# The expert stage without its padding turn, and a fill of the pipeline in an order of its own

### What is the reference?

```python
# x: (32, 256, 256) = 32 batches of 256 tokens, D = 256; 16 heads of 16; 8 experts of inner size 512, top 2
x = x + attention(x * (1 + gate))          # rope on q, k, v and (inverse) on the output; softmax
                                           # gate = sigmoid(silu(cond @ W1.T + b1) @ W2.T + b2)
h = gated_recurrence(x, cond)              # sigmoid gates, cumulative log and cumulative sum over the tokens
...
logits = h @ gate_w                        # (8192, 8); softmax, the two largest, renormalised: combine
for e in range(8):
    out = out + (silu(h @ gate_proj_w[e]) * (h @ up_proj_w[e]) @ down_proj_w[e]) * combine[:, e:e + 1]
return x + out
```

### What does the change do?

The number of turns goes from 136 to 135: 7 are peeled and 128 run in loops; TensorE's loop has 64 turns in its body and runs twice. Three memsets go from VectorE to GpSimd, with a semaphore of their own (areas_set). For batch 0 alone, VectorE rotates keys and queries, with a fixed order of the splits between ScalarE and VectorE, and ScalarE's queue stores and loads the queries. ScalarE's order in the first two steps that have keys is written out.

```diff
...
-NBLK = -(-BLOCKS // XBUF) * XBUF
+NBLK = BLOCKS
+FIRST_BLOCKS = NBLK % XBUF or XBUF
...
         GATE_CONSTS, CONSTS = 16 * 2, 16 * len(SETUP_LOADS[2:])
...
-        SETUP_DONE = 7
+        SETUP_DONE, AREAS_SET = 4, 3
...
-            def turn(i, base):
-                for k in range(XBUF):
+            def turn(i, base, n):
+                for k in range(n):
                     body(*(Batch(i, base + k - s, NBLK, XBUF) for s in stages))
-            turn(None, 0)
-            with eng.Fori(0, NBLK // XBUF - 1) as i:
-                turn(i, XBUF)
-            if max(stages):
-                turn(None, NBLK)
+            turn(None, 0, FIRST_BLOCKS)
+            with eng.Fori(0, (NBLK - FIRST_BLOCKS) // XBUF) as i:
+                turn(i, FIRST_BLOCKS, XBUF)
+            turn(None, NBLK, max(stages))
...
 
...
             def store_queries(b):
-                if b.there:
+                if b.there and b.has(1):
...
...
             def load_queries(b):
-                if b.there:
+                if b.there and b.has(1):
...
                 row = sp.value_load(row_tab[0:1, bass.ds(n.index, 1)], min_val=0, max_val=PAD_ROW)
...
             def rope_q(b):
-                if b.there:
+                if b.there and b.has(1):
...
             def rope_k(b):
-                if b.there:
+                if b.there and b.has(1):
...
                 with_total(n("gates"))
                 rope_values(n("g_v"))
+            pool.memset(v_aug.rearrange("p a g k -> p (a g) k")[:, :, HD:], 1.0).then_inc(areas_set, 1)
+            pool.wait_ge(areas_set, 1)
+            pool.memset(hrow[:], 0.0).then_inc(areas_set, 1)
+            pool.wait_ge(areas_set, 2)
+            pool.memset(k_rows[SPLIT_ROWS:SCORE_ROWS], -1.0).then_inc(areas_set, 1)
+            pool.wait_ge(areas_set, AREAS_SET)
...
 
...
...
             act.wait_ge(setup_done, SETUP_DONE)
-            all_steps(act, step, until=DRAIN)
+            first, second = Batch(None, 0), Batch(None, 1)
+
+            def first_batch():
+                key(first)
+                query(first)
+                scaled_inputs(second)
+                high_part(first, k_rope, k_split, g_k, k_stored, a_k0)
+                middle_part(first, k_rest, k_split, v_k1, a_k1)
+                high_part(first, q_rope, q_split, g_q, q_stored, a_q0)
+                middle_part(first, q_rest, q_split, v_q1, a_q1)
+                key(second)
+                query(second)
+                act.wait_ge(v_q.sem, v_q.of(first))
+                act.dma_start(q_parts.rearrange("x p t -> p x t"),
+                              q_split[:].rearrange("p c (a t) -> p (c a) t", a=2)).then_inc(q_stored.sems[0], 16)
+                act.wait_ge(q_stored.sems[0], q_stored.of(first))
+                qv = q_parts.rearrange("x (i h) t -> (x i) (h t)", h=NH)
+                row = 0
+                for parts in (3, 2, 1):
+                    n = parts * HD
+                    act.dma_start(q_rows[row:row + n, 0].rearrange("p h t -> p (h t)"), qv[0:n, :]).then_inc(q_loaded.sems[0], 16)
+                    row += n
+
+            def second_batch(s):
+                n = s.batch
+                high_part(n("ck0"), k_rope, k_split, g_k, k_stored, a_k0)
+                high_part(n("cq0"), q_rope, q_split, g_q, q_stored, a_q0)
+                middle_part(n("ck1"), k_rest, k_split, v_k1, a_k1)
+                middle_part(n("cq1"), q_rest, q_split, v_q1, a_q1)
+                scaled_inputs(n("y"))
+
+            def step_of_fill(s):
+                if s.i is None and s.offset == STAGES["a_k"]:
+                    first_batch()
+                elif s.i is None and s.offset == STAGES["a_k"] + 1:
+                    second_batch(s)
+                else:
+                    step(s)
+
+            all_steps(act, step_of_fill, until=DRAIN)
...
                 outputs(last(0), 2)
...
             v.memset(eps_sb[:], EPS).then_inc(setup_done, 1)
-            v.memset(v_aug.rearrange("p a g k -> p (a g) k")[:, :, HD:], 1.0).then_inc(setup_done, 1)
-            v.memset(k_rows[SPLIT_ROWS:SCORE_ROWS], -1.0).then_inc(setup_done, 1)
             v.memset(lc[:, :, 0:1], 0.0).then_inc(setup_done, 1)
-            v.memset(hrow[:], 0.0).then_inc(setup_done, 1)
...
             v.tensor_scalar(g1[:], g1[:], 1.0, None, ALU.add).then_inc(setup_done, 1)
+            v.wait_ge(areas_set, AREAS_SET)
             v.wait_ge(setup_done, SETUP_DONE)
...
                 row_max(n("rm4"), 4)
                 take_ranks(n("ranks"))
                 row_max(n("rm5"), 5)
-                first_rest(n("sk1"), k_rope, k_split, k_rest, a_k0, v_k1)
+                if n("sk1").has(1):
+                    first_rest(n("sk1"), k_rope, k_split, k_rest, a_k0, v_k1)
...
-                first_rest(n("sq1"), q_rope, q_split, q_rest, a_q0, v_q1)
...
                 scaled_info(n("hm"))
...
+            def first_rope(x, to, ready, done):
+                v.wait_ge(ready.sem, ready.of(Batch(None, 0)))
+                tt(t1[:], x, rqk[:, 0], ALU.mult).then_inc(v_steps, 1)
+                tt(t2[:], x, rqk[:, 1], ALU.mult).then_inc(v_steps, 1)
+                v.wait_ge(v_steps, steps.up(2))
+                tt(to[:, 0:NT], t1[:, 0:NT], t1[:, NT:], ALU.subtract).then_inc(v_steps, 1)
+                tt(to[:, NT:], t2[:, 0:NT], t2[:, NT:], ALU.add).then_inc(done.sem, 1)
+                v.wait_ge(v_steps, steps.up(1))
+
+            def first_batch():
+                b = Batch(None, 0)
+                v.wait_ge(consts_in, CONSTS)
+                first_rope(k_lin[:], k_rope, a_k, g_k)
+                first_rest(b, k_rope, k_split, k_rest, a_k0, v_k1)
+                first_rope(q_lin[:], q_rope, a_q, g_q)
+                last_rest(b, k_rest, k_split, a_k1, v_k)
+                first_rest(b, q_rope, q_split, q_rest, a_q0, v_q1)
+                last_rest(b, q_rest, q_split, a_q1, v_q)
+
+            first_batch()
             all_steps(v, step, [(steps, V_STEPS * UNROLL)], DRAIN)
...
             def last_rope_outputs():
...
                     if u == 0:
+                        if not b.has(1):
+                            pe_.wait_ge(areas_set, AREAS_SET)
                         pe_.wait_ge(max_loaded.sems[b.par], max_loaded.of(b))
...
                     last.then_inc(f_y.sem, 1)
 
-            per_loop = 2 * XBUF
-            for k in range(XBUF):
-                ffn(*(Batch(None, k - n, NBLK, XBUF) for n in range(3)), k == XBUF - 1)
-            with pe_.Fori(0, (NBLK - XBUF) // per_loop) as i:
+            per_loop = 8 * XBUF
+            for k in range(FIRST_BLOCKS):
+                ffn(*(Batch(None, k - n, NBLK, XBUF) for n in range(3)), k == FIRST_BLOCKS - 1)
+            with pe_.Fori(0, (NBLK - FIRST_BLOCKS) // per_loop) as i:
                 for k in range(per_loop):
-                    ffn(*(Batch(i, XBUF + k - n, NBLK, XBUF, per_loop) for n in range(3)), k == per_loop - 1)
+                    ffn(*(Batch(i, FIRST_BLOCKS + k - n, NBLK, XBUF, per_loop) for n in range(3)), k == per_loop - 1)
             for k in range(2):
                 ffn(*(Batch(None, NBLK + k - n, NBLK, XBUF) for n in range(3)), False)
```

More of the change, by code:

```diff
@@ L307, in build @@
         gate_in, consts_in = sem("gate_in"), sem("consts_in")
+        areas_set = sem("areas_set")
         setup_done = sem("setup_done")
@@ L627, in load_block @@
                 sp.dma_start(xb[:, n.par], sorted_rows[bass.ds(row, P), :]).then_inc(xb_in.sems[n.par], 16)
-            for k in range(XBUF):
-                load_block(Batch(None, k, NBLK, XBUF))
-            with sp.Fori(0, NBLK // XBUF - 1) as i:
-                for k in range(XBUF):
-                    load_block(Batch(i, XBUF + k, NBLK, XBUF))
-            for k in range(XBUF):
-                sp.wait_ge(added.sems[k], 16 * NBLK // XBUF)
+            ahead = FIRST_BLOCKS + XBUF
+            for k in range(ahead):
+                load_block(Batch(None, k, NBLK, XBUF))
+            with sp.Fori(0, (NBLK - ahead) // XBUF) as i:
+                for k in range(XBUF):
+                    load_block(Batch(i, ahead + k, NBLK, XBUF))
+            for k in range(XBUF):
+                sp.wait_ge(added.sems[k], 16 * len(range(k, NBLK, XBUF)))
         @block.gpsimd
@@ L760, in add_block @@
                     in_=ysb[:, n.par % 2], in_offset=None, compute_op=ALU.add).then_inc(added.sems[n.par], 16)
-            for k in range(XBUF):
+            for k in range(FIRST_BLOCKS):
                 add_block(Batch(None, k, NBLK, XBUF))
-            with pool.Fori(0, NBLK // XBUF - 1) as i:
+            with pool.Fori(0, (NBLK - FIRST_BLOCKS) // XBUF) as i:
                 for k in range(XBUF):
-                    add_block(Batch(i, XBUF + k, NBLK, XBUF))
+                    add_block(Batch(i, FIRST_BLOCKS + k, NBLK, XBUF))
         @block.scalar
@@ L922, in hidden_rows @@
                     act.wait_ge(pe["hid"].sem, pe["hid"].of(d))
+                    if not d.has(1):
```

(10 more changed lines are left out.)

### Where does the old version spend its time?

One profiled execution on the slowest core, in us unless ns is written; L12 is line 12 of the kernel. 1 busy time (PEld: TensorE's weight loads), 2 busy tenths in 40 slices (PEclk: granted clock), 3 DMA queues, 4 the chain that ended last, 5 costly groups with the idle time before them and its releaser, 6 DMA issues.

```text
span 1705.1 us, 38764 instructions
## 1 busy us (share of the span) xinstructions
PE 1579.2 (93%) x10530; PEld 1241.0 (73%) x10531; DVE 1334.9 (78%) x2888; ACT 1125.9 (66%) x1948; POOL 907.1 (53%) x807
## 2 busy tenths in 40 slices
PE   3899999999999999999999848999999999999997
PEld 3467777777777777767676637888888888888886
DVE  3677898989898989898998677777677767767775
ACT  2467787878787878787787854555555555555554
POOL 3465778677777777777776441333333333333333
PEclk8799999999999999999999969999999999999999
DMA  5556545464545464546455252333333333333332
GB/s 167 118 124 162 148 125 140 123 139 113 143 113 142 110 152 109 151 103 148 113 140 182 92 183 50 56 57 54 57 55 53 57 57 55 53 57 57 54 54 34
DMA packets 144485, 174.83 MB, mean 103 GB/s; under 512 B 18096, under 2 KB 128944, under 8 KB 139440
## 3 DMA queue, kind: packets, MB, share of 16 engines
q1 hardware_dynamic: 118128, 137.94, 31.0%
q0 software_dynamic: 25728, 35.67, 12.7%
q10 hardware_dynamic: 576, 0.56, 0.1%
HBM read 102.98 MB, written 70.59 MB: 102 GB/s over the span
## 4 chain that ended last, share of the span: by engine, by line
PE 71%; DVE 13%; issue 6%; DMA 4%; SPq 2%; ACT 1%; POOL 1%; DVEq 0%; POOLq 0%; ACTq 0%
PE ps_job L1478 14%; PE ps_st L1712 11%; PE ps_st L1737 11%; PE ps_job L1749 7%; PE ps_job L1506 5%; DVE mx L1068 4%; PE ps_sm L1543 4%; PE ps_job L1753 4%; PE ps_sm L1728 3%; DMA scores_mem<-q_parts 3%; PE ps_st L1524 3%; PE ps_job L1565 3%; DVE mid_mem L1038 2%; PE ps_sm L1721 2%; PE ps_job L1491 2%
## 5 line engine op out<-in xcount | busy, mean ns | idle before, releaser
L757 POOL DMA_INDIRECT out_rows<-ysb,xb x136 | 211.6, 1556 | 472.1 <-DVE ysb L1421 418.6
L1068 DVE TENSOR_REDUCE mx<-ps_sm 128x2 f32<-128x512 f32 x512 | 337.8, 682 | 19.5 <-PE ps_sm L1543 17.9
L1007 ACT CAST wd_parts<-wd_all 128x1024 fp32r x136 | 142.5, 1048 | 289.5 <-PE ps_job L1753 289.5
L1038 DVE TENSOR_TENSOR wd_parts<-wd_all,wd_parts 128x1024 fp32r<-128x1024 f32 x136 | 166.7, 1226 | 183.6 <-ACT wd_parts L1007 183.3
L797 ACT ACTIVATE att_mem<-ps_st 128x1024 f32<-128x1024 f32 x256 | 249.4, 1033 | 5.7 <-PE ps_st L1524 5.2
L1543 PE MATMUL ps_sm<-scores_mem 96*128 96x256 bf16 x1024 | 191.9, 280 | 42.1 <-DVE mx L1068 27.2
L1737 PE MATMUL ps_st<-wu_high,xb_T 128*128 x544 | 204.4, 417 | 3.4 <-DVE wu_low L1038 3.4
L1712 PE MATMUL ps_st<-wg_high,xb_T 128*128 x544 | 194.2, 397 | 6.3 <-issue 5.0
L718 POOL DMA_INDIRECT sorted_rows<-hrow,slots x128 | 137.1, 1071 | 86.0 <-issue 46.0
L1478 PE MATMUL ps_job<-mid_mem 128*128 128x256 f32 x752 | 180.8, 383 | 0.0
L1543 PEld LDWEIGHTS ps_sm<-scores_mem 96*128 96x128 bf16 x1024 | 87.9, 101 | 102.3 <-DVE mx L1068 60.2
(11 more groups left out here) (211 smaller groups left out, 3609.4 us busy)
## 6 DMA issues: line engine op xcount, KB each, us to landing
scores_mem<-k_parts SPq DMA_DIRECT2D x384, 64.0 KB, 5.5
xb<-sorted_rows SPq DMA_DIRECT2D x136, 136.0 KB, 2.1
k_parts<-stage_mem SPq DMA_DIRECT2D x32, 384.0 KB, 2.7
q_parts<-stage_mem SPq DMA_DIRECT2D x32, 384.0 KB, 3.0
scores_mem<-q_parts SPq DMA_DIRECT2D x32, 384.0 KB, 4.5
stage_mem<-in_xT SPq DMA_DIRECT2D x32, 256.0 KB, 2.7
scores_mem<-q_parts SPq DMA_DIRECT2D x32, 256.0 KB, 5.4
mid_mem<-in_xT SPq DMA_DIRECT2D x32, 256.0 KB, 5.3
```

The source lines that it names most:

```text
L757: pool.indirect_dma_start(out=out, out_offset=bass.IndirectOffsetOnAxis(ap=xb[:, n.par, ROW_ID:ROW_ID + 1].bitcast(U32), axis=0), in_=ysb[ ...
L1007: act.copy(wd_parts[:, :, 0], wd_all[:, bass.ds(column, 2 * FF)].rearrange("p (k d) -> p k d", k=4)).then_inc(f_wh.sem, 1)
L1038: return v.tensor_tensor(o, a, b, op)
L1068: v.tensor_reduce(mx[:, :, h], ps_sm[h % 2][:], AX.X, ALU.max).then_inc(v_max.sem, 1)
```

### How fast was the old version?

| | |
|---|---|
| median of 3 runs | 1709.04 us (1707.99 to 1711.52) |
| the profiled execution: time, span | 1707.11 us, 1705.1 us |
| TensorE busy, share of the span | 1579.2 us, 93% |
| VectorE, ScalarE, GpSimd busy | 78%, 66%, 53% |
| mean granted TensorE clock | 0.975 |
| ScalarE's first scaled inputs (L838) begin | 15.88 us |
| TensorE's first projection (L1478) begins | 16.93 us |
| first store of keys, of queries issued | 32.11 us, 32.88 us |
| first loads of queries issued (three in a row) | 37.72 us |
| first matmul of an expert turn in the loop, and of the next turns | 1053.13, 1057.96, 1063.28, 1068.16 us |

### What was expected?

TensorE, 93% busy, was taken to bound the expert stage, and a chain of dependencies the fill. 4.8 + 2.9 + 5.9 = 13.6 us took 1709.0 to 1695.4 us; predicted 1695.5 us, range 1690.5 to 1703.

### What happened to the run time?

New time over old: 0.9955, so close to no change.

| | before | after |
|---|---|---|
| median, timed together | 1709.04 us (1707.34 to 1714.42, 6 runs) | 1702.13 us (1700.88 to 1704.43, 6 runs) |
| the same kernels on a second occasion | 1709.60 us (1706.63 to 1715.55, 16 runs) | 1700.26 us (1695.62 to 1703.56, 6 runs) |
| ratio, 95% interval | | 0.9955 (0.9941 to 0.9969); second occasion 0.9938 (0.9921 to 0.9955) |
| profiled execution: time, span | 1707.11 us, 1705.1 us | 1700.98 us, 1699.1 us |

A forecast was written before the change was run, and what follows sets the result against it.

The forecast's parts named there:

- One turn less, 4.8 us: Expert stage: turns inside the loop body start 4.83 us apart, so one turn less was worth 4.8 us.
- Fewer jumps in TensorE's loop, 2.9 us: Expert stage: bodies of 64 turns leave three of nine issue gaps; six times 0.49 us gives 2.9 us.
- The way to the other side: Expert stage: 64-turn body costs 0.15 us issue time in each of 128 turns, 19 us, about 1715 us; slower: chance 0.04.
- The fill, 5.9 us: Start of the kernel: first scores, at 44.30 us before, should start near 38.4, 5.9 us earlier.
- The gate, 1.8 us: Fill: gate's product on VectorE no longer queues behind the 6.88 us memset; up to 3 us, 1.8 counted as an estimate.
- The memsets on GpSimd: Fill: GpSimd's memsets were left without a price, taken to end before the keys are ready at about 19.5 us.
- Rotations on VectorE and tighter splits, 2.3 us: Fill: rotations at 0.68 us a product instead of GpSimd's 1.26, and tighter splits, bring the query store about 2.3 us earlier.
- The queries' loads ahead of the keys' second half, 1.8 us: Fill: the queries' loads no longer queue behind the keys' loads on SyncE, about 1.8 us.
- Everything behind follows: After the fill: everything behind the first scores was to come earlier with them, by 5.9 us.

### Why was the prediction right in its direction and too large?

The measured gain is 6.9 us (1709.04 to 1702.13), 9.3 on a second occasion (1709.60 to 1700.26); 13.5 were forecast, and the forecast range, 1690.5 to 1703, held the result. The main cause of the gain is the padding turn that went: with it alone taken out the kernel took 1704.51 us against 1709.78, and the trace of the expert stage got 5.1 us shorter. The rest is the fill, which brings a few microseconds that differ from execution to execution. With the new fill alone the kernel took 1702.56 us, the same ratio to the kernel before, 0.9964, as with the turn alone; but the turn is the part that is there in every trace, and it is 5.1 of the 6.9 us. The fewer jumps bring nothing. The forecast was too large by them, 2.9 us that did not come, and by a fill whose first scores came 3.9 and 2.1 us earlier in the two traces of the changed kernel, where 5.9 was counted.

**One turn less, 4.8 us: right.** A turn starts 4.83 us after the one ahead, TensorE is never idle between, and the stage shrank by that and 0.3 more.

**Fewer jumps in TensorE's loop, 2.9 us: wrong.** This is a step that failed. The prediction multiplied a price of 0.49 us, that of the first head, by six. The later heads of 16-turn bodies cost 0.8 to 1.0 us with the turn behind them, so six saved would give about 5 us; but the price was taken to hold for a longer body, and it does not. With 64 turns in the body its instructions are brought from memory on every pass (38 packets of 16 KB in the stage instead of 6), and the one jump back cost 5.9 us: a 4.0 us gap, and a next turn of 6.52 us at a lower clock. Put back to 16 turns, the same kernel's stage takes 643.15 us where it took 642.85 and, in a second trace, 644.08. The two prices about cancel. With 32 turns, three such jumps made the kernel slower than before: 1714.27 us against 1709.60. The Trainium skill, in "Runtime: NRT & Kernel Launch", section "Instruction fetch mechanics", says that a taken branch whose target lies outside the current window of two pages has to wait for a DMA of that page. It gives TensorE a memory of 128 KiB for instructions, refilled in blocks of 16 KiB. The traces agree that a jump back can wait for such a transfer: the body of 32 turns, 11 packets (176 KB), was fetched anew on each pass, and two packets moved while its head waited. They differ in where that begins: the body of 16 turns, an estimated 88 KB by half of those 11 packets and so more than two blocks, was not fetched again at any of its seven jumps.

**The way to the other side that the prediction named, a longer body costing issue time within each turn: did not happen.** Turns inside the 64-turn body take the same 4.82 us. The danger of the long body lay at the jump, and in the clock behind the gap, where the prediction had no price.

**The fill, 5.9 us: too large at the first scores, and held to be one number.** It had three terms, which the traces tell apart; none was tried by itself.
- The gate, 1.8 us. The product did start 2.7 us earlier, but the first scaled inputs then waited for batch 0's inputs to land, and these land when they land: ScalarE began at 14.99, 15.22, 15.21, 16.48 and 16.09 us in five traces with the new fill, and at 15.88 before. The prediction had seen this limit, and put it at about 14 us. The term is between 0.9 and -0.6 us.
- The memsets on GpSimd, left without a price: the long one ended at 9.73 us, well ahead of the first keys (19.83 us). Two casts on VectorE waited for it, and the inputs landed later still.
- Rotations on VectorE and tighter splits, 2.3 us: right. From the start of batch 0's projections to the store of its queries it takes 13.3 us (16.04 to 29.32), where it took 16.0 (16.93 to 32.88): 2.7 us.
- The queries' loads ahead of the keys' second half, 1.8 us: mostly lost. They are issued 5.4 us earlier, with a store only 3.6 us earlier, so the queue did give 1.8. But the time from the first issue to the first scores rose from 6.6 to 8.1 us, which leaves 0.3. They now share the DMA engines with twelve key loads issued from 29.93 us on, where before six were issued ahead of them and six behind; that this is the cause was not tried.

So the first scores lead by 3.9 us in one trace of the changed kernel and by 2.1 in another, not by 5.9.

**"Everything behind follows": right for a shift as such, but buried in the next five steps.** A start made later by a second memset (first scores 9.15 us later) made the kernel 9.3 us slower in the median (5.8 to 10.8 by the ratio's interval), so little or nothing behind absorbs a shift. Yet in the steady steps the lead over the one trace of before was 0.7, 2.2, 5.3, 4.6 and 1.8 us in five traces with the same fill, and -1.1 in a trace with the old fill. TensorE waits for the queries of batches 1, 2 and 4 in all eight traces, for 0.2 to 3.5 us. Take the waits of batches 2 and 4 and the granted clock over the 8 us behind each: it was 1.00 behind the six waits of 0.2 to 1.5 us, and 0.60 to 0.79 behind seven of the ten of 2.1 to 3.5 us (0.79 behind the wait that ended at 86.73 us, of 2.27, in the first trace of the changed kernel; 1.00 behind the one that ended at 84.95, of 1.23, with the new fill alone). In the trace with the lead of 0.7, two sets of six key loads took SyncE's queue 1.2 and 1.6 us longer to issue than usual, and in each of the two stretches a packet of instructions moved. In all eight traces, up to 165 us, ten such sets took over 3.4 us, and they are just the ones within which such a packet moved; that the queue was held for instructions is the likely reading, and was not tried by itself. The fill alone measured 1702.56 us against 1709.78, ratio 0.9964 (0.9950 to 0.9978): 3.8 to 8.5 us, if the ratio's interval is taken of 1709.78.

What stays open: how much the fill gives on average. The five traces give 2.9 us in the mean, but against one trace of the kernel before whose run, 1707.11 us, was itself 1.9 us under that kernel's median. By the times the fill alone gives 6.2 us with 2.4 to either side; on top of the missing turn, with 16 turns in a body, it gives 6.4 (1704.51 to 1698.09 us); and the changed kernel, less the 5.1 us of the turn, leaves it 1.8 on one occasion and 4.2 on the other. So it is shown in all five traces that the first scores came less than 5.9 us earlier (1.8 to 3.9), and it is not shown that the fill gives less than 5.9 in the end. Why the waits for the queries differ between executions of the same instructions was not tried.

### What carries over to other kernels?

Take whole turns out before the gaps between them: on a stage that TensorE fills, a turn is worth its length, and it was the only one of the three parts that came out as priced in every trace. A longer loop body saves jumps only while it is kept; past that every jump cost 5.9 to 7.5 us here, so look at the instruction queue in the profile (six packets and then none, through seven jumps, was the sign of a body that is held). Where you clear the queue ahead of a critical product, look up what arrives next; here it was the input's own load, 2 to 3.6 us behind.

### What did the runs show of the hardware?

- A jump back to instructions that were not kept left TensorE idle for 4.0 to 4.7 us, and the granted clock behind the gap was 0.68 over 4 us in one trace, 0.50 over 4 us in another (1372 to 1376 us, the second trace of the changed kernel) and 0.55 over 6 us with bodies of 32 turns. The turn at the head came 4.2 to 4.8 us late, and the turn behind it, at the lower clock, took 1.7 to 2.8 us more than usual.
- Moving a memset to GpSimd did not free VectorE for two casts while it ran. GpSimd's memset of two rows of 8,192 bf16 took 6.92 us, VectorE's 6.88. Two casts of 128x128 on VectorE, which took 0.16 and 0.21 us in the kernel before, began at 5.22 and 5.36 us in the changed kernel and took 4.59 and 4.51 us, until the memset on GpSimd ended at 9.73. The two in the timeline before:

```profile
...
12.32 0.16 DVE L1048 CAST ident_b<-small_sb 128x128 bf16<-128x128 f32 x1
...
12.40 0.21 DVE L1049 CAST counters<-small_sb 128x128 bf16<-128x128 f32 x1
...
```

The second of them and the next cast, in the timeline after:

```profile
...
5.36 4.51 DVE L1095 CAST counters<-small_sb 128x128 bf16<-128x128 f32 x1
...
9.80 0.21 DVE L1096 CAST counters<-small_sb 128x128 bf16<-128x128 f32 x1
...
```

  In a trace where the constants landed later the cast began at 5.82 and took 3.99 us, to the same end. The Trainium skill, in "SBUF — State Buffer", section "Who interferes with whom", has a VectorE copy or cast in its two-port mode and a GpSimd instruction exclude each other for a whole instruction; these rows agree with it, though none shows the mode of the casts. It cost little here: the gate's product came at 10.19 us with its sigmoid ready at 9.43, and the inputs landed later than either.
- The time of this kernel scatters by 4 to 9 us between executions (1695.62 to 1703.56 for the changed kernel on one occasion). From trace to trace with the same fill the lead in the steady steps differed by up to 4.6 us, with waits of TensorE for loads and the clock granted behind them in the first five steps; the stretch from the last store of keys to the first expert turn took 112.5 to 115.5 us in the eight traces. One trace of each kernel can't price a part of 3 us that lies there.
